# Target rows of a graph network's first edge layer: two float32r parts in place of three bf16 parts

### What is the reference?

```python
# x: 1250 x 512; edge_dst, edge_src: 40000; edge_attr: 40000 x 32
pre = irrep_linear(x, W_pre0, b_pre0, W_pre1)
p0, p1 = split_irreps(pre)                       # 1250 x 128, 1250 x 128 x 3
pd0 = p0[edge_dst]
ip1 = jnp.einsum('eum,eum->eu', p1[edge_dst], p1[edge_src]) / 3.0
s0 = jnp.concatenate([pd0, pd0, ip1], axis=-1)
...
w = ssp(edge_attr @ W_f1) @ W_f2 * (ssp(s0 @ W_s1) @ W_s2)   # ssp(x) = softplus(x) - log 2
```

### Which lines change?

The 384 numbers of a node are kept as two float32r parts (the value copied to float32r, and what that leaves) in place of three bf16 parts, so `target` makes two products where there were three. ScalarE writes the turned one-hot twice, as float32r for these products (`hot_t`) and as bf16 for those of the hidden layer (`hot_tb`), whose 64 numbers stay in three bf16 parts.

```diff
--- before.py
+++ after.py
@@ -931,7 +931,7 @@
         return outer.enter_context(nc.sbuf_tensor(name, shape, dt))
 
 
-    k.p1_parts = keep("p1_parts", [P, TILES * 3 * 384], BF16)
+    k.p1_parts = keep("p1_parts", [P, TILES * 2 * 384], F32R)
 
 
     k.ph_parts = keep("ph_parts", [P, TILES * 3 * PAD], BF16)
@@ -1006,7 +1006,7 @@
                  lambda act, t, ps: copy_to(k, act, p1[:, t], ps[:, 0:384 + HID]))
         s2 = k.sem("node_split")
         k.tables = k.sem("tables")
-        rest2 = sb("rest2", [P, TILES, 384])
+        rest2 = sb("rest2", [P, TILES, HID])
         with nc.Block() as block:
             @block.sync
             def _(sp):
@@ -1017,11 +1017,14 @@
             @block.vector
             def _(dve):
                 st = Steps(dve, s2)
-                pv = k.p1_parts[:].rearrange("p (t i c) -> p t i c", t=TILES, i=3)
-                split3(k, nc.vector, st, p1[:, :, 0:384], [pv[:, :, i] for i in range(3)], rest2[:])
+                pv = k.p1_parts[:].rearrange("p (t i c) -> p t i c", t=TILES, i=2)
+                st.done(nc.vector.tensor_copy(pv[:, :, 0], p1[:, :, 0:384]))
+                st.settle()
+                st.done(nc.vector.tensor_tensor(pv[:, :, 1], p1[:, :, 0:384], pv[:, :, 0].bitcast(F32), ALU.subtract))
+                st.settle()
                 pv = k.ph_parts[:].rearrange("p (t i c) -> p t i c", t=TILES, i=3)
                 split3(k, nc.vector, st, p1[:, :, 384:384 + HID], [pv[:, :, i, HID:2 * HID] for i in range(3)],
-                       rest2[:, :, 0:HID])
+                       rest2[:])
 
         n1 = sb("n1", [P, COLS])
         hid = sb("hid", [P, 2, COLS])
@@ -1091,7 +1094,8 @@
         record = [sb(f"rec_h{b}", [P, SUB, REC]) for b in range(SLOTS)]
         source = [sb(f"source{b}", [P, SUB, 384]) for b in range(SLOTS)]
         hot = [sb(f"hot{b}", [P, SUB, P], BF16) for b in range(2)]
-        hot_t = [sb(f"hot_t{b}", [P, GROUP], BF16) for b in range(2)]
+        hot_t = [sb(f"hot_t{b}", [P, GROUP], F32R) for b in range(2)]
+        hot_tb = [sb(f"hot_tb{b}", [P, GROUP], BF16) for b in range(2)]
         attr_t = [sb(f"attr_t{b}", [EA32, GROUP]) for b in range(2)]
         prod = [sb(f"prod{b}", [P, 3, P]) for b in range(2)]
         ip = [sb(f"ip{b}", [P, SUB, P]) for b in range(2)]
@@ -1191,10 +1195,10 @@
                     if n.reaches(1) or t >= 2:
 
                         pe.wait_ge(multiplied, n.g * SUB + t - 1)
-                    for j in range(3):
+                    for j in range(2):
                         last = nc.tensor.matmul(ps_target[t % 2], hot_t[n.two][:, t * P:(t + 1) * P],
-                                                k.p1_parts[:, bass.ds(row_tile * (3 * 384) + j * 384, 384)],
-                                                start=j == 0, stop=j == 2)
+                                                k.p1_parts[:, bass.ds(row_tile * (2 * 384) + j * 384, 384)],
+                                                start=j == 0, stop=j == 1)
                     last.then_inc(target_out, 1)
 
                 def ip_flips(n):
@@ -1218,7 +1222,7 @@
                         for at, w0 in halves:
                             last = nc.tensor.matmul(ps_hid[n.two],
                                                     k.ph_parts[:, bass.ds(row_tile * (3 * PAD) + j * PAD + w0, P)],
-                                                    hot_t[n.two][:, at], start=False, stop=False)
+                                                    hot_tb[n.two][:, at], start=False, stop=False)
                     last.then_inc(begun, 1)
 
                 def end_hidden(n):
@@ -1288,7 +1292,8 @@
                     if n.reaches(2):
 
                         act.wait_ge(begun, n.g - 1)
-                    s.activation(hot_t[n.two][:], ps_hot, ACT.Copy).then_inc(hot_copied, 1)
+                    s.activation(hot_t[n.two][:], ps_hot, ACT.Copy)
+                    s.activation(hot_tb[n.two][:], ps_hot, ACT.Copy).then_inc(hot_copied, 1)
 
                 def copy_attr(n):
                     s.activation(attr_t[n.two][:], ps_attr, ACT.Copy).then_inc(attr_copied, 1)
```

### What does the profiler show before the change?

One profiled execution on the slowest core, in us unless ns is written; L12 is line 12 of the kernel. 1 busy time (PEld: TensorE's weight loads), 2 busy tenths in 40 slices (PEclk: granted clock), 3 DMA queues, 4 the chain that ended last, 5 costly groups with the idle time before them and its releaser, 6 DMA issues. The chain is left out here.

```text
span 4398.9 us, 65605 instructions
## 1 busy us (share of the span) xinstructions
PE 3744.3 (85%) x19500; PEld 2473.2 (56%) x19523; DVE 2399.2 (55%) x4277; ACT 1787.7 (41%) x3519; POOL 1967.7 (45%) x1967
## 2 busy tenths in 40 slices
PE   7999926659983899996999999994979998799984
PEld 4666612225532577774777777772445776357762
DVE  6444417861024599995888888874331344224345
ACT  1111017751001355554666666651112664126641
POOL 1888889970000466666999999950000000000001
PEclk9999969999996799998999999997999999899997
DMA  3222222010001466786555555533100100000000
GB/s 89 52 51 51 44 56 67 22 75 0 0 0 31 138 199 197 198 179 172 157 160 158 159 159 158 158 91 131 61 0 28 38 24 1 20 18 19 24 1 24
DMA packets 296551, 352.91 MB, mean 80 GB/s; under 512 B 127045, under 2 KB 234689, under 8 KB 296170
## 3 DMA queue, kind: packets, MB, share of 16 engines
q0 software_dynamic: 60928, 168.30, 14.7%
q1 hardware_dynamic: 217846, 164.89, 13.1%
q10 hardware_dynamic: 17652, 18.05, 1.2%
HBM read 299.49 MB, written 51.28 MB: 80 GB/s over the span
## 5 line engine op out<-in xcount | busy, mean ns | idle before, releaser
L300 PE MATMUL psum<-other_hot,attr_parts 125*96 125x512 bf16 (+1 forms) x2880 | 524.6, 345 | 44.6 <-DVE other_hot L364 44.6
L280 POOL DMA_INDIRECT records<-stage,index x320 | 441.5, 1380 | 179.8 <-issue 179.8
L1504 PEld LDWEIGHTS psum<-message,scaled 128*128 128x128 f32 x2112 | 402.4, 191 | 205.1 <-issue 169.0
L1504 PE MATMUL psum<-message,scaled 128*128 128x256 f32 x2112 | 514.1, 380 | 0.0
L1467 POOL TENSOR_SCALAR mhot<-lane,rec_m 128x128 bf16<-128x128 f16 x352 | 466.9, 1327 | 12.4
L300 PEld LDWEIGHTS psum<-other_hot,attr_parts 125*96 125x96 bf16 x2880 | 341.9, 124 | 226.4 <-DVE attr_parts L358 32.0
L1536 ACT ACTIVATE scaled<-mhot,rec_m 128x128 f32<-128x128 bf16 x1408 | 445.1, 390 | 2.1 <-POOL mhot L1467 2.1
L1457 POOL DMA_INDIRECT xsrc<-xs_d,rec_m x352 | 363.1, 1032 | 107.1 <-issue 63.1
L1168 POOL DMA_INDIRECT source<-p_d,rec_h x352 | 333.6, 948 | 168.1 <-issue 82.7
L539 PE MATMUL psum<-other_wide,key_hot 128*128 128x512 bf16 (+1 forms) x1034 | 207.4, 348 | 193.0 <-POOL key_hot L499 191.7
L1502 PE MATMUL psum<-message,scaled 128*128 128x512 f32 x704 | 360.2, 593 | 0.0
(11 more groups left out here) (282 smaller groups left out, 6466.4 us busy)
## 6 DMA issues: line engine op xcount, KB each, us to landing
stack<-stack_d SPq DMA_DIRECT2D x352, 128.0 KB, 3.6
stack_d<-parts SPq DMA_DIRECT2D x176, 128.0 KB
features<-in_edge_attr SPq DMA_DIRECT2D x20, 750.0 KB
near_by<-by_target_d SPq DMA_DIRECT2D x20, 640.0 KB, 4.0
w<-in_L_gnn_W SPq DMA_DIRECT2D x4, 2048.0 KB
record<-records SPq DMA_DIRECT2D x88, 80.0 KB, 1.8
rec_h<-records SPq DMA_DIRECT2D x88, 80.0 KB
rec_m<-records SPq DMA_DIRECT2D x88, 80.0 KB, 2.7
```

Source lines behind the costliest of these rows:

```text
L280: nc.gpsimd.indirect_dma_start(k.records[:, :], bass.IndirectOffsetOnAxis(ap=index[b][:, f:f + 1], axis=0), stage[b][:, f, :], None).then_ ...
L300: mm = nc.tensor.matmul(ps_sums[:, c0:c0 + cw], parts[n.two][:, j, f], hot[f][:, c0:c0 + cw], start=n.fixed and n.g == 0 and f == 0 and j ...
L1504: last = nc.tensor.matmul(by_kind[:, 0:2 + m:1 + m], scaled[t][:, 1 + m], message[t][:, 4 + m:8:3 - m], start=False, stop=t == SUB - 1 and ...
```

### What were the times without the change?

| what | us |
|---|---|
| time, median of 3 runs | 4397.59 (4393.01 to 4402.19) |
| the profiled execution's own time | 4401.06 |
| its span | 4398.9 |
| stage of `edge_hidden` with its products, 1479.8 to 1996.0 | 516.20 |
| in it: TensorE busy | 509.93 |
| in it: VectorE busy | 462.92 |
| in it: ScalarE busy | 285.17 |
| in it: granted TensorE clock, share of full speed | 0.99 |
| one group: ScalarE's copy to `hot_t` (L1291) | 0.60, from 1705.12 |
| the first product that uses this copy (L1195) | from 1708.58 |

### Did it help?

Run time went down by 0.93%.

| what | before | after |
|---|---|---|
| time, median of 4 runs, us | 4399.89 | 4357.24 (4353.53 to 4364.15) |
| ratio to the kernel before | | 0.9907, 95% interval 0.9889 to 0.9925 |
| span of the profiled execution, us | 4398.9 | 4356.0 |
| making of the parts (first pass over `p1` to the first pass behind the parts), us | 1376.81 to 1392.85: 16.04 | 1380.57 to 1390.22: 9.65 |
| stage of the edges' first layer, from its first target product to the message stage's first product, us | 1479.8 to 2013.5: 533.7 | 1477.6 to 1974.3: 496.7 |

The change made the kernel 43 us faster. Nearly all of it lies in two places: 37.0 us in the stage and 6.4 us in the making of the parts. What is left is within what two executions differ by.

The account below looks back on a forecast made before the run. TensorE was taken to bound the edges' first layer, with VectorE close behind limiting the gain. 4397.6 - 36 (stage) - 6.3 (preparing the rows) = 4355 us; predicted 4356 us, between 4343 and 4380.

Parts of the forecast that it names:

- Which engine binds: Edges' first layer: TensorE is busy 509.9 of 516.2 us; VectorE, close behind, can use only its 0.46 us of waiting a group.
- How much VectorE could give: Edges' first layer: VectorE's waits for the target's rows, 0.46 us a group, 40.2 us in all, limit the gain.
- TensorE's products: Edges' first layer: eight float32r products cost about 1.30 us against 1.94 for twelve bf16, TensorE 0.65 us a group shorter.
- The allowance for new waits: Edges' first layer: nine tenths of 40.2 us, 36 us, is gained, the rest left for small new waits between TensorE and VectorE.
- ScalarE's second copy: Edges' first layer: one more copy of about 0.60 us a group on ScalarE costs nothing.
- The making of the parts: Preparing the rows: two VectorE passes, 2.16 and 4.16 us, fall away from a chain with nothing beside them, saving 6.3 us.
- The strongest way to slower: Edges' first layer: float32r streams at half rate, 0.32 us a product, kernel 4446 us; chance of slower 0.05.
- weight loads hold the products to 0.22 us apart: Edges' first layer: float32r products 0.22 us apart save only 16 us in the stage, kernel 4375 us; no chance given.

### Why was the prediction right in size, and where its steps missed?

The kernel went from 4399.9 to 4357.2 us (ratio 0.9907, 0.9889 to 0.9925); 4356 was forecast. The main cause of the outcome is that TensorE set the pace of the edges' first layer and now makes two products for each target in place of three: a group of edges takes 5.20 us in place of 5.73. With only the third bf16 product left out of the old kernel, and no float32r at all, the kernel took 4358.9 us at the same pace of 5.20 us. So it is the number of products, and neither the format nor anything beside it, that brings the gain; what float32r adds is finer parts, which the times don't measure.

Point by point:

- Which engine binds. The prediction said that TensorE bound the stage and that VectorE, which waited 0.46 us a group for the rows of the target, would stop the gain. Both are so. With one float32r product in place of two, and one of the four gathers left out, the pace stayed at 5.18 us while VectorE was busy 40.00 of 40 us: this is VectorE's own limit. But VectorE stops the gain by a hair only, as TensorE turned out to need the same.
- How much VectorE could give. Here a term was mis-sized: the cap was read as the idle time of 0.46 us, 40 us in all. The pace fell by 0.53 us, 47 us in all. VectorE's two multiplications and what follows took 1.48 us from start to start with the wait between them and take 0.93 us without it, so the wait was worth 0.55 us a group: operations that follow each other directly overlap in part, and an idle time in the trace leaves that out.
- TensorE's products. The prediction had float32r as fast as bf16, 0.65 us a group less for TensorE and so 5.08 us of its own. That step missed: with one of four gathers left out and VectorE's sum shortened by a third, the pace stayed at 5.18 us, with VectorE waiting 39.7 us for TensorE, so TensorE got only 0.54 us shorter (5.727 - 5.184). Float32r products of 384 columns start 0.17 to 0.18 us apart, bf16 ones 0.162; eight times the difference is 0.1 us, which is the part that was missing. It cost nothing, since VectorE needs 5.18 us as well. The pair of 512 columns in the message stage, from which the prediction took one column per cycle, showed the difference already: its second product starts 0.226 us ahead of the next operation, where bf16 products of 512 columns start 0.215 us apart. The weight loads of the turned one-hot went from 98 to 193 ns, but they needn't hold products apart by that: six products of 128 columns whose weight loads take 193 ns as well start 0.11 us apart. What adds the 0.01 us isn't shown. The Trainium skill, in "TensorE: Matmul & The Clock Gate", section "Weight-path perf modes — Fast Weight Load (FWL) and DoubleRow", says that the fast weight load is used where there are 128 weights and the type isn't FP32; by that rule and these two durations the load of float32r goes the slow way, as that of float32 does (190 ns in the message stage). The same page, section "Wait — 56ns, not 53.3ns?", gives N / 2.4 + about 2.5 ns from start to start of products that follow each other at the clock of 2.4 GHz, which makes an estimate of 162.5 ns at 384 columns. The bf16 products of this trace agree (162 ns, at a granted clock of 1.00 of full speed), and the float32r ones lie about 12 ns above.
- The allowance for new waits. The prediction took a tenth off VectorE's 40 us, 4 us, for waits between TensorE and VectorE. What came was another loss: some 10 us of the 47 us were given back by late gathered rows, and the prediction didn't weigh GpSimd's gathers at all. They take 0.95 us each and 0.30 us between two, and in the changed kernel they are issued without a pause; of 65.6 us of waiting for free buffers 5.6 us are left. The rows of a group are now asked for 6.0 us ahead of their use in place of 13.6 (medians). In the last groups of the stage the gathers' packets take 0.37 us in place of 0.17; in the old kernel this cost 2.6 us, now five groups take 11.6 us more than at the pace. In all VectorE waits seven times, 17.5 us, for gathered rows, where it waited four times, 12.2 us. With one gather of four left out of the changed kernel it waits once, 5.1 us, and the stage is 15 us shorter (kernel 4339.9 us, ratio 0.9853). That the forecast 36 us of the stage met the measured 37 is thus luck, two misses that cancel: 7 us too little from the pace, and 6 us too little given back.
- ScalarE's second copy. Forecast to be free, and it is: added alone to the old kernel it gave a ratio of 1.000 (0.999 to 1.001).
- The making of the parts. 6.3 us were forecast, and the chain is 16.04 - 9.65 = 6.4 us shorter: it has nothing beside it, so a pass saved is time saved.

The strongest way to slower, float32r at half the rate, didn't come: 0.17 to 0.18 us a product, not 0.32. Nor did weight loads hold the products to 0.22 us apart, which would have saved only 16 us in the stage.

The gathers don't hold the pace at 5.20 us by themselves: in 13 groups of the changed kernel four of them take only 5.00 to 5.03 us. In most groups one of the four takes about 1.14 us in place of 0.95, and it is always one that starts 1.23 to 1.27 us before VectorE's one-hots. VectorE's groups without such a gather have a median of 5.19 us, those with one 5.20. It fits these numbers, but wasn't tested, that the gathers so fall into step with VectorE and win back little of their lead.

What stays open: TensorE and VectorE (5.18 us each) are so close that the traces can't say which one holds the changed kernel at each moment. What stretches the one gather isn't shown, nor why the packets slow down at the stage's end. The run with three gathers took away some of the DMA engines' work together with GpSimd's, so it doesn't say how much either brings; and two kernels alike in this differed by 5 us in what isn't pace.

### What carries over to other kernels?

A bound engine gives only what the next one leaves, so look at all of them, those that only feed buffers too: count per unit of work what each would take without any wait, GpSimd's gathers with the gaps between them included, and not only the engine that waits today. The waits of a feeder for free buffers show its lead; where a gain uses up most of them (here 60 of 65.6 us), data comes with less time to spare, and a slow stretch of transfers costs part of the gain. And a wait between two operations is worth the distance from start to start that it adds, not the idle time that the trace prints.

### What did the runs show of the hardware that was not expected?

- A float32r product of 384 columns with 128 x 128 weights costs 0.17 to 0.18 us in a row of them, about 8% more than a bf16 one (0.162 us); its weight load lasts 193 ns against 98 ns and still overlaps the product ahead of it.
- ScalarE writes 128 x 512 elements from a bf16 PSUM tile as float32r in 597 ns and as bf16 in 592 ns: the wider output costs nothing.
- VectorE's cast of 128 x 3840 elements from float32 took 2.16 us to float32r and to bf16 alike, and the subtraction with either output 4.16 us.
- GpSimd's gathers of 128 rows take 0.95 us and 0.30 us ahead of each, 5.00 us for four, unless one starts 1.23 to 1.27 us before VectorE writes the first one-hot of a group (some that start 1.10 to 1.20 us before take 1.04 to 1.06): in the changed kernel all 61 such gathers took 1.13 to 1.16 us, and so did 74 with the third bf16 product left out of the old kernel and 69 with one float32r product. Four then take 5.20 us, as from 1701.33 to 1706.53 us in this timeline of GpSimd in the changed kernel; VectorE's one-hots follow in the sixth line. The last five lines, of GpSimd, are of a stretch without such a gather: 5.01 us from 1656.31 to 1661.32. What of VectorE's work makes the gather longer isn't shown.

```profile
1701.33 0.95 POOL L1172 DMA_INDIRECT source<-p_d,rec_h  x1 [0.30 <-issue]
1702.59 0.95 POOL L1172 DMA_INDIRECT source<-p_d,rec_h  x1 [0.30 <-issue]
1703.84 0.95 POOL L1172 DMA_INDIRECT source<-p_d,rec_h  x1 [0.30 <-issue]
1705.09 1.13 POOL L1172 DMA_INDIRECT source<-p_d,rec_h  x1 [0.30 <-issue]
1706.53 0.95 POOL L1172 DMA_INDIRECT source<-p_d,rec_h  x1 [0.30 <-issue]
1706.33 0.75 DVE L1326 TENSOR_SCALAR hot<-lane,rec_h 128x128 bf16<-128x128 f16 x4
...
1656.31 0.95 POOL L1172 DMA_INDIRECT source<-p_d,rec_h  x1 [0.30 <-issue]
1657.57 0.95 POOL L1172 DMA_INDIRECT source<-p_d,rec_h  x1 [0.30 <-issue]
1658.82 0.95 POOL L1172 DMA_INDIRECT source<-p_d,rec_h  x1 [0.30 <-issue]
1660.07 0.95 POOL L1172 DMA_INDIRECT source<-p_d,rec_h  x1 [0.30 <-issue]
1661.32 0.94 POOL L1172 DMA_INDIRECT source<-p_d,rec_h  x1 [0.30 <-issue]
```

- A packet of the gathers took 0.17 us in the middle of the stage and 0.37 us in its last 40 us of gathers, with fewer bytes moved.
